# Attention with one run of all scores a unit, in three pairs of banks

## The edit

The scores of a unit's second and third step and of the next unit's first step become one run at the end of an iteration (`last_scores`). Each of the three steps has its own pair of banks (4 and 5, 0 and 1, 2 and 3). Key and query projections go into the pair 0 and 1, and no longer share one bank with the V projection. The five parts of the transposes stand together, in the order 4, 0, 1, 2, 3, in banks 2, 3 and 7. In the copies out of PSUM, ScalarE takes parts 0 and 2 and VectorE 4, 1 and 3. Keys and queries are kept for two units ahead rather than three. GpSimd signals three times a unit rather than twice. In the mixture the pieces that run ahead move to other places, and its banks are renumbered.

```diff
-        LEAD = 3
+        LEAD = 2
...
-        TURN_0, TURN_1 = bank[4], bank[5]
-        BO, BM = bank[6], bank[7]
+        PAIR = (bank[4:6], bank[0:2], bank[2:4])
+        (BK, BQ), BO, BM = PAIR[1], bank[6], bank[7]
+        TURNS = (4, 0, 1, 2, 3)
+        TURN_BANK = {4: bank[2], 0: bank[3], 1: BM, 2: bank[2], 3: bank[3]}
...
+        def last_scores(j, scores, read, normalise):
+
+            first = j + 2 < UNITS
+            scores(j + 1, 1)
+            scores(j + 1, 2)
+            if first:
+                scores(j + 2, 0)
+            for s in (1, 2):
+                for i in range(2):
+                    read(j + 1, s, i)
+            if first:
+                read(j + 2, 0, 0)
+            normalise(j + 1, 1)
+            if first:
+                read(j + 2, 0, 1)
...
             for j in range(UNITS + 1):
-                now, more, lead = j < UNITS, j + 1 < UNITS, j + LEAD < UNITS
+                now, more = j < UNITS, j + 1 < UNITS
+                if j + LEAD < UNITS:
+                    project_k(j + LEAD)
+                    project_q(j + LEAD)
+                if now:
+                    normalise(j, 2)
+                if j + 3 < UNITS:
+                    project_v(j + 3)
                 for n in (3 + 2 * j, 4 + 2 * j):
                     if n < len(w3):
                         split_w(n)
                 if (j + 4) % PER == 0 and j + 4 < UNITS:
                     split_h((j + 4) // PER)
-                if more:
-                    scores(j + 1, 0)
-                    read(j + 1, 0, 0)
-                    read(j + 1, 0, 1)
-                if lead:
-                    project_v(j + 3)
-                if j and now:
-                    normalise(j, 2)
+                if j > PER and j % PER == 2:
+                    collect(j // PER - 1)
                 ahead(j, 0)
                 if j:
                     apply(j - 1)
                 ahead(j, 1)
                 if j % 2 and j > 2:
                     project_out((j - 3) // 2)
-                    if j % PER == 1:
-                        collect(j // PER - 1)
-                if now:
-                    turn(j, 0)
-                    turn(j, 1)
-                ahead(j, 2)
-                if lead:
-                    project_k(j + LEAD)
                 if more:
                     normalise(j + 1, 0)
+                ahead(j, 2)
                 if now:
-                    turn(j, 2)
+                    for part in TURNS:
+                        turn(j, part)
+                ahead(j, 3)
                 if more:
-                    scores(j + 1, 1)
-                    scores(j + 1, 2)
-                    read(j + 1, 1, 0)
-                if lead:
-                    project_q(j + LEAD)
-                if more:
-                    read(j + 1, 1, 1)
-                ahead(j, 3)
-                if now:
-                    turn(j, 3)
-                if more:
-                    read(j + 1, 2, 0)
-                    read(j + 1, 2, 1)
-                if now:
-                    turn(j, 4)
-                if more:
-                    normalise(j + 1, 1)
+                    last_scores(j, scores, read, normalise)
                 yield
```

More of the change, by code:

```diff
@@ L284, in build @@
         UNITS = PER * B
-        at = Region(ARENA - 3072)
-        LEAD = 3
+        at = Region(ARENA - 2048)
+        LEAD = 2
         qT = [at.take(f"qT{i}", [P, S]) for i in range(LEAD)]
@@ L312, in build @@
         dots = at.take("dots", [P, NT, D])
-        assert at.at <= ARENA - 3072
+        assert at.at <= ARENA - 2048
         stats1 = sb("stats1", [P, NT, 6])
@@ L1307, in build @@
         pt_at = [0, 4 * P, 8 * P, 7 * P]
-        TURN_0, TURN_1 = bank[4], bank[5]
-        BO, BM = bank[6], bank[7]
+        PAIR = (bank[4:6], bank[0:2], bank[2:4])
+        (BK, BQ), BO, BM = PAIR[1], bank[6], bank[7]
+        TURNS = (4, 0, 1, 2, 3)
+        TURN_BANK = {4: bank[2], 0: bank[3], 1: BM, 2: bank[2], 3: bank[3]}
         def s_of(j, s, i, qc):
-            return bank[(3 * j + s) % 2 * 2 + i][:, s_at[qc]:s_at[qc] + (qc + 1) * P]
-        def exps(k):
-            return 8 * (k // 3) + EXPS[k % 3]
+            return PAIR[s][i][:, s_at[qc]:s_at[qc] + (qc + 1) * P]
+        def last_scores(j, scores, read, normalise):
[12 more added lines that the diff above has]
+                read(j + 2, 0, 1)
         def attention_order(split_w, split_h, project_q, project_k, project_v, project_out, scores, read, turn, normalise, apply, collect, ahead):
@@ L1327, in attention_order @@
                 project_v(c)
[L1328 to L1332, removed]
+            scores(0, 0)
+            read(0, 0, 0)
+            read(0, 0, 1)
+            normalise(0, 0)
+            last_scores(-1, scores, read, normalise)
             yield
             for j in range(UNITS + 1):
-                now, more, lead = j < UNITS, j + 1 < UNITS, j + LEAD < UNITS
+                now, more = j < UNITS, j + 1 < UNITS
[6 more added lines that the diff above has]
+                    project_v(j + 3)
                 for n in (3 + 2 * j, 4 + 2 * j):
@@ L1399, in attention_tensor, with claim, project @@
         def attention_tensor(ahead):
[L1400 to L1409, removed]
+            free = {}
+            def claim(b):
+                if id(b) in free:
+                    T.wait_ge(*free[id(b)])
+            def project(kind, j, into):
+                claim(into)
                 T.wait_ge(at_w, min(j // 4, 3) * 3 + 1 + kind)
@@ L1413, in project @@
                 for n, (left, right) in enumerate(((w_hi, h_hi), (w_hi, h_lo), (w_lo, h_hi))):
-                    last = T.matmul(BM[:, :], left[:, j % 4, :], right, start=(n == 0), stop=(n == 2))
+                    last = T.matmul(into[:, :], left[:, j % 4, :], right, start=(n == 0), stop=(n == 2))
                 last.then_inc(at_proj, 1)
             def project_q(j):
-                project(1, j)
-                free["m"] = (at_qk, j + 1)
+                project(1, j, BQ)
+                free[id(BQ)] = (at_qk, j + 1)
             def project_k(j):
-                project(2, j)
-                free["m"] = (at_kk, j + 1)
+                project(2, j, BK)
+                free[id(BK)] = (at_kk, j + 1)
             def project_v(c):
                 q, t = c // 4, c % 4
-                m_free()
+                claim(BM)
                 if t == 0:
@@ L1435, in project_v @@
                 last.then_inc(at_vps, 1)
-                free["m"] = (at_v, c + 1)
+                free[id(BM)] = (at_v, c + 1)
             def project_out(g):
                 T.wait_ge(at_o, g + 1)
-                m_free()
+                claim(BM)
                 for t in range(NT):
@@ L1443, in project_out @@
                 last.then_inc(at_wo, 1)
-                free["m"] = (at_add, g + 1)
+                free[id(BM)] = (at_add, g + 1)
             def scores(j, s):
@@ L1450, in scores @@
                     T.wait_ge(at_kk, j + 1)
-                step = 3 * j + s
-                if step >= 2:
-                    T.wait_ge(at_max, exps(step - 1))
+                for i in range(2):
+                    claim(PAIR[s][i])
+                    free[id(PAIR[s][i])] = (at_max, 8 * j + EXPS[s] + (i + 1) * len(STEPS[s]))
                 for qc in STEPS[s]:
@@ L1467, in turn @@
             def turn(j, part):
+                T.wait_ge(at_norm, 3 * j + (2, 2, 3, 3, 1)[part])
+                into = TURN_BANK[part]
+                claim(into)
                 if part in (0, 2):
[L1469 to L1479, removed]
+                    last = turned(j, part // 2, 0, 0, into)
                 elif part in (1, 3):
-                    turned(j, part // 2, 1, 0, TURN_1)
-                    last = turned(j, part // 2, 3, 3 * P, TURN_1)
-                else:
-                    turned(j, 0, 2, 0, TURN_0)
-                    last = turned(j, 1, 2, 2 * P, TURN_0)
+                    turned(j, part // 2, 1, 0, into)
+                    last = turned(j, part // 2, 3, 3 * P, into)
+                else:
+                    turned(j, 0, 2, 0, into)
+                    last = turned(j, 1, 2, 2 * P, into)
                 last.then_inc(at_tr, 1)
+                free[id(into)] = {4: (at_ptv, 3 * j + 1), 0: (at_pta, 2 * j + 1), 1: (at_ptv, 3 * j + 2), 2: (at_pta, 2 * j + 2), 3: (at_ptv, 3 * j + 3)}[part]
             def apply(j):
@@ L1494, in apply @@
                     if n == 0:
-                        T.wait_ge(at_ptv, 3 * j + 2)
+                        T.wait_ge(at_pta, 2 * j + 2)
                     elif n == 1:
-                        T.wait_ge(at_pta, 2 * j + 2)
-                    elif n == 3:
                         T.wait_ge(at_ptv, 3 * j + 3)
@@ L1514, in project_q @@
                 A.wait_ge(at_proj, 2 * j + 2)
-                A.activation(qT[j % LEAD], BM[:, :], ACT.Copy, scale=-DH ** -0.5).then_inc(at_qk, 1)
+                if j >= LEAD:
```

(52 more changed lines are left out.)

## The program it belongs to

```python
q = (x @ Wq).reshape(B, S, 2, h, dh)      # h = 16, dh = 64; k and v likewise
s1 = jnp.einsum('bshd,bthd->bhst', q1, k1) * scale
s2 = jnp.einsum('bshd,bthd->bhst', q2, k2) * scale
a1, a2 = (jax.nn.softmax(jnp.where(causal, s, neg_inf), axis=-1) for s in (s1, s2))
o = einsum('bhst,bthd->bshd', a1, v1) - lam * einsum('bhst,bthd->bshd', a2, v2)
out = (o.reshape(B, S, h * dh) * (1.0 - LAMBDA_INIT)) @ Wo
```

## The kernel as it stood

| what | before |
|---|---|
| time, median of 3 runs | 1304.69 us (1302.21 to 1307.94) |
| profiled execution: its time / its span | 1305.58 us / 1304.3 us |
| TensorE matmul busy | 1156.3 us (89%) |
| VectorE busy | 940.0 us (72%) |
| ScalarE busy | 637.2 us (49%) |
| GpSimd busy | 458.5 us (35%) |
| granted TensorE clock, mean | 0.964 of full |
| chain that ended last: TensorE / VectorE | 69% / 17% |

### Its profile

The page is one execution under the profiler, slowest core; times in us unless marked ns, Lnnn a source line. Parts: engine busy times, 40 slices in busy tenths (PEclk is TensorE's granted clock), DMA queues, the critical chain, the costliest instruction groups (busy, mean ns, idle before and its releaser), DMA issues.

```text
span 1304.3 us, 21594 instructions
## 1 busy us (share of the span) xinstructions
PE 1156.3 (89%) x7086; PEld 768.0 (59%) x7102; DVE 940.0 (72%) x3272; ACT 637.2 (49%) x1668; POOL 458.5 (35%) x720
## 2 busy tenths in 40 slices
PE   0967669999998658899999999999999999989997
PEld 0866636666555534566665666656666566646776
DVE  1596878999989336777777777776777787766667
ACT  0210035555555315566565565656656577654442
POOL 0326242333323104434433434434344355432210
PEclk9988989999999857999999999999999999999999
DMA  9000020000000000000000000000000000000000
GB/s 269 28 1 1 14 84 1 1 1 2 1 1 1 1 1 1 1 2 1 1 1 1 2 2 1 1 1 2 2 1 1 1 1 2 1 1 3 9 9 15
DMA packets 19949, 15.23 MB, mean 12 GB/s; under 512 B 2432, under 2 KB 18816, under 8 KB 19712
## 3 DMA queue, kind: packets, MB, share of 16 engines
q1 hardware_dynamic: 19840, 13.86, 3.6%
HBM read 12.81 MB, written 1.05 MB: 11 GB/s over the span
## 4 chain that ended last, share of the span: by engine, by line
PE 69%; DVE 17%; issue 7%; ACT 4%; POOL 3%; DMA 1%; SPq 1%; DVEq 0%; POOLq 0%; ACTq 0%
PE bank L1457 12%; PE bank L1463 10%; PE bank L1501 10%; PE bank L1414 8%; PE bank L1762 4%; PE bank L1434 4%; PE bank L1783 4%; PE bank L969 3%; PE bank L1442 3%; DVE prob L1244 2%; ACT prb L1523 2%; DVE prb L1602 1%; PE bank L954 1%; DVE xm_e L719 1%; PE bank L936 1%
## 5 line engine op out<-in xcount | busy, mean ns | idle before, releaser
L1548 POOL TENSOR_SCALAR prb<-prb,rnorm 128x512 f32<-128x512 f32 (+3 forms) x512 | 274.4, 552 | 410.4 <-DVE rnorm L1620 405.9
L1523 ACT ACTIVATE prb<-prb,negmax 128x512 f32<-128x512 f32 (+3 forms) x512 | 281.1, 552 | 186.0 <-DVE negmax L1602 186.0
L1602 DVE CUSTOM_DVE_ANT_0 prb<-bank,mask 128x512 f32<-128x512 f32 (+3 forms) x512 | 220.7, 487 | 13.9 <-PE bank L1457 5.4
L1463 PE MATMUL bank<-ident,prb 128*128 128x128 f32 x1280 | 175.2, 276 | 17.3 <-POOL prb L1548 10.5
L1463 PEld LDWEIGHTS bank<-ident,prb 128*128 128x128 f32 x1280 | 149.0, 142 | 50.7 <-POOL prb L1548 24.0
L1457 PE MATMUL bank<-kT,qT 64*128 64x512 f32 (+3 forms) x1024 | 176.0, 463 | 2.1 <-DVE negmax L1602 2.1
L1501 PE MATMUL bank<-prbT,vv 128*64 128x512 f32 (+3 forms) x1024 | 152.2, 439 | 1.0 <-ACT prbT L1530 1.0
L1611 DVE COPY prbT<-bank 128x512 f32<-128x512 f32 x128 | 87.1, 681 | 44.1 <-PE bank L1463 43.0
L1530 ACT ACTIVATE prbT<-bank 128x512 f32<-128x512 f32 x128 | 75.3, 588 | 77.9 <-PE bank L1463 77.9
L1501 PEld LDWEIGHTS bank<-prbT,vv 128*64 128x64 f32 x1024 | 63.3, 136 | 84.4 <-issue 81.4
L1457 PEld LDWEIGHTS bank<-kT,qT 64*128 64x128 f32 x1024 | 79.4, 189 | 42.9 <-issue 27.1
(11 more groups left out here) (427 smaller groups left out, 2034.3 us busy)
## 6 DMA issues: line engine op xcount, KB each, us to landing
x<-in_x SPq DMA_DIRECT2D x2, 512.0 KB, 6.5
ew2T<-in_ew2T SPq DMA_DIRECT2D x1, 1024.0 KB, 8.3
ew<-in_ew SPq DMA_DIRECT2D x1, 1024.0 KB, 5.9
wq<-in_Wq SPq DMA_DIRECT2D x2, 512.0 KB, 5.2
wk<-in_Wk SPq DMA_DIRECT2D x2, 512.0 KB, 7.6
wv<-in_Wv SPq DMA_DIRECT2D x1, 1024.0 KB, 8.2
out<-res SPq DMA_DIRECT2D x16, 64.0 KB, 1.5
wmod<-in_wmod SPq DMA_DIRECT2D x2, 384.0 KB, 6.5
```

The source lines that it names most:

```text
L1463: last = T.transpose(into[:, at + (qc - kc) * P:at + (qc - kc + 1) * P], prb[j % 2][:, i, p_at[qc] + kc * P:p_at[qc] + (kc + 1) * P], iden ...
L1523: A.activation(v, v, ACT.Exp, scale=-1.0, bias=negmax[j % 2][:, place[qc], i:i + 1], accum_out=rowsum[j % 2][:, place[qc], i:i + 1]).then_ ...
L1548: last = G.tensor_scalar(v, v, rnorm[j % 2][:, place[qc], i:i + 1], 1.0, ALU.mult, ALU.mult)
L1602: V.tensor_tensor_reduce(prb[j % 2][:, i, p_at[qc]:p_at[qc] + (qc + 1) * P], s_of(j, s, i, qc), mask[:, (NT - 1 - qc) * P:S], 1.0, LARGEST ...
```

## Expected

TensorE was taken to set the attention's pace; joined runs save 0.45 to 0.65 us a unit, 29 to 42 us in 64 units, less 0.1 a unit and some 3 us for the last units: 1278 us, range 1262 to 1296.

## On the chip

The edit saved 2.9% of the run time.

The changed kernel took 1265.05 us (median of 4 runs, 1264.34 to 1270.37) against 1303.77 us before: a ratio of 0.9707 with a 95% interval of 0.9672 to 0.9742, so 38.7 us less. The profiled execution of the changed kernel was the slowest of its four (1270.37 us, span 1269.0 us); the spans of the two profiles differ by 35.3 us, and that is what the traces have to account for.

What follows compares the result with a forecast made beforehand.

Steps and rivals of the forecast that it cites:

- 0.45 to 0.65 us a unit from joined runs: Attention of layer 1: fewer run starts on TensorE save this much a unit, 29 to 42 us in 64 units.
- the change has to be costed as TensorE time a unit, plus whatever new waits its order makes: Attention of layer 1, about 525 to 1175 us: TensorE sets the pace, busy 99.00 us from 700 to 800 us.
- The size of joining: Transposes on TensorE: each run costs about 0.10 us on top, so three runs becoming one save 0.2 us.
- Scores and projections: TensorE: two score runs becoming one save 0.15 to 0.25 us a unit, three projections standing together 0.1 to 0.2.
- The longer chain: Behind the single score run: about 6.5 us through exponentials and normalisations, against 7 us of TensorE work; fits narrowly.
- The 0.1 us a unit taken off for it: Allowance in each attention unit because the chain behind the single score run fits only narrowly.
- the 3 us taken off for the last units: Last attention units: some 3 us lost because they have no projections to hide the chain.
- the regrouped mixture: Mixture: its regrouped pieces were counted as nothing.

## Looking back

### Why the prediction was right in its range and off in its reasons

The time, 1265.05 us, lay within the forecast of 1262 to 1296 and 13 us under its likeliest value of 1278. But the reason given, 0.45 to 0.65 us a unit from joined runs, delivered 0.12. That the sum came out in the range is luck, as the steps below show.

The main cause of the 38.7 us is that TensorE stood still less around and between the units, and less that its work in a unit became denser. Of the 35.3 us between the two profiled spans, 20.4 lie at the start of the attention, about 9 in waits ahead of the transposes that came only in some units, and 7.4 in a denser pace; 1.5 lie in smaller things, and the part ahead of the attention took 3.2 back. At the start, separate banks for the first key and query projections account for about 10 us: the kernel before with that alone took 1294.31 us, 10.3 less, and the changed kernel without it took 1275.03 us, 10.0 more, though its trace shows only 7.7 of these at the start. Another 8.6 go with the rest of the change: from the first scores to the first copy of attention output it took 39.0 us in the order before, with or without the shared bank, and 30.3 to 31.1 in the new one. How much of this is a higher clock and how much shorter waits stays open.

- **The step that failed first: "the change has to be costed as TensorE time a unit, plus whatever new waits its order makes".** The start was never looked at: the attention was taken to run from 525 us, while its first projection stood at 465.09. There one bank served all first projections: a wait of 0.69 to 0.79 us after each, at a granted clock of 0.50. To the first scores this took 20.7 us, against 10.6 with separate banks alone and 9.0 after the whole change. The trace of the kernel before held it: the clock row of its page has a 5 where the attention begins.
- **Low clock and waits are two costs.** With 24 transposes that add no result put on TensorE ahead of the start, the clock of the kernel before was at its upper level, 1.00, until the ninth projection, and the nine took 14.9 us instead of 20.7; the time fell by 6.3 us, to 1298.30. What kept the clock low before was not isolated: with the same waits it was 0.50 in one kernel and 1.00 in the other. The Trainium skill, in "TensorE: Matmul & The Clock Gate", section "A second HAM failure mode: psum-queue depth-cycling", says of a bf16 kernel that short pauses of the engine between groups of matmuls, as it cycles through PSUM banks, made its clock swing between full and half rate. The trace agrees only in that short pauses and a low clock went together: with pauses under 0.8 us after every third matmul the clock did not swing, it stayed at 0.50 for the 20.7 us of the start.
- **The size of joining, taken as 0.10 us for each run of transposes saved, had the wrong sign for the transposes.** Three runs became one, 0.2 us were to be saved a unit, and over a pair of units the transposes went from 4.80 to 5.23 us. Five parts now follow one another through three banks, so that the fourth waits for VectorE's copy of the first. In the order before, other matmuls stood between them and hid the copies. With five banks the transposes took 4.79 us a pair and the kernel 1248.78 us, 16.3 less. Even so the joined run was no shorter than the three runs before (4.80), so the 0.4 us a pair that was to be saved is not seen; in one unit of two it still stands for 0.2 us, by the trace until VectorE has read a bank that the output projection has just used.
- **Scores and projections came out near what was told.** They gained 0.24 and 0.44 us a pair, where 0.3 to 0.5 and 0.2 to 0.4 had been forecast: the scores a little less, the projections a little more. On the switch between kinds of matmul, the Trainium skill states in "TensorEngine Tiling (Array Packing)", section "Key Properties", that changing the tiling mode drains TensorE. The trace does not decide it: behind the last projection the products with V start 0.32 us after it (859.57 to 859.89 us), where one projection matmul follows another at 0.23. But a joint on the full array, without such a change, cost as much: in the kernel before, the second projection matmul behind the transposes started 0.34 us after the first (892.77 to 893.11).
- **The longer chain was sized well, and held.** 6.5 us had been forecast from the start of the scores to the normalised tiles, against 7 us until the transposes ask. In the regular units the transposes ask 7.0 to 8.0 us after the scores start (865.89 to 872.89 and 855.17 to 863.19), and TensorE does not stand idle for GpSimd there. The 0.1 us a unit taken off for it was not needed. The chain does show where no projections hide it, in one of the last units: the scores start at 1108.20 us, and the transposes 6.3 us later, behind a wait of 1.45 us for GpSimd. But the 3 us taken off for the last units were not lost: the last two pairs took 40.4 us together, against 41.8 before, and from the last copy of attention output to the end it was 132.9 us both times, the regrouped mixture included.
- **What nobody priced: slack in the irregular units.** Every 16 units the kernel before collects a batch's output on VectorE, and splits new inputs; the copies and normalised tiles that TensorE waits for stood behind that. Its idle time ahead of the transposes was 13.3 us between the first and the last output copy, 6.9 of it in these units, and 4.2 after. The change also moves the collecting to another place, so it is open whether that or the new order of the rest took these waits away: this is read from the traces alone, and no run moved the steps by themselves.

So a miss in one direction (transposes) and two gains that had not been counted (start, irregular units) together came near the forecast, by chance.

### What to carry to other kernels

Before joining parts that write PSUM into one run, count the banks against the copies: a part that reuses a bank waits for its copy, and work from elsewhere that stood between had been hiding it. Price a reordering not only in the steady unit but also at the first units and at the irregular ones, and look at the clock row of the page there: a short serial start can be worth more than a tenth of a microsecond in each of 64 units.

### What the runs showed of the hardware that was not expected

The clock of the start differed between runs whose work there was much alike. With the projections in two banks the kernel before had the upper level from 466 us, and fell to 0.62 in the first scores (472 to 476 us); the changed kernel, with the same pauses of 0.78 us between its V projections, kept 1.00 through its first scores, up to 486 us, and then had 0.50 for 3.4 us. And in the run with 24 float32 transposes ahead of the first projection (from 456.68 us, 3.96 us of work) the clock rose from 0.50 to 0.96 in the stretch 459 to 460 us, while TensorE had been running transposes alone. Which of these differences moved the clock was not shown.
